# Moving one second-layer group of the feed-forward matmuls behind the next stage's first first-layer group

## What was changed

In each window the second-layer group of chunk 5 of the stage before was issued first, ahead of `ffn1` of chunk 0. It now follows chunk 0, the second network's work of step 0 and the aggregation. Chunks 6 and 7 keep their places behind `ffn1` of chunks 1 and 2. The arithmetic, the buffers and the other engines' programs are the same.

```diff
                 for step in range(MF):
-                    if step == 0 and has(it, k - 1):
-                        ffn2(it, k - 1, MF - LAG2)
                     if has(it, k):
                         ffn1(it, k, step)
                     if step == 0 and l1 and phase == 2:
...
                         aggregate(pts, xs[(k + 1) % SLOTS], agg_ps)
                     if step == 2 and first(it, k) and k == -1:
                         hidden_bias(1)
-                    if 0 < step < LAG2 and has(it, k - 1):
+                    if step < LAG2 and has(it, k - 1):
                         ffn2(it, k - 1, MF - LAG2 + step)
```

## What the kernel has to compute

```python
for l in range(3):
    scores = leaky(si[:, :, None] + sj[:, None, :] + attn_b[l])     # masked
    attn = softmax(scores, axis=-1)
    agg = einsum('bij,bjd->bid', attn, x)
    h = layernorm(x + agg, g1[l], beta1[l])
    ff = gelu(h @ W1[l] + b1[l]) @ W2[l] + b2[l]
    x = layernorm(h + ff, g2[l], beta2[l])
...
h = relu(layernorm(x0 + x))
e = leaky(h @ W.T @ a1 + (h @ W.T @ a2).T)
x = x0 + x + elu(softmax(where(adj == 0, -1e9, e)) @ h)
```

## The kernel as it stood

| | before |
|---|---|
| median of 3 runs | 2466.16 us |
| profiled execution, its own time | 2467.64 us |
| span of that execution | 2465.8 us |
| TensorE (PE) matmul busy | 2400.0 us, 97% |
| VectorE (DVE) busy | 2013.9 us, 82% |
| ScalarE (ACT) busy | 2025.9 us, 82% |
| GpSimd (POOL) busy | 1674.1 us, 68% |
| granted TensorE clock, mean | 0.991 |
| chain that ended last | PE 82%, DVE 6%, ACT 6%, POOL 4% |

### One profiled run, no edit

One profiled execution on the slowest core, in us unless ns is written; L12 is line 12 of the kernel. 1 busy time (PEld: TensorE's weight loads), 2 busy tenths in 40 slices (PEclk: granted clock), 3 DMA queues, 4 the chain that ended last, 5 costly groups with the idle time before them and its releaser, 6 DMA issues.

```text
span 2465.8 us, 48330 instructions
## 1 busy us (share of the span) xinstructions
PE 2400.0 (97%) x16104; PEld 1695.9 (69%) x16104; DVE 2013.9 (82%) x7199; ACT 2025.9 (82%) x4205; POOL 1674.1 (68%) x1610
## 2 busy tenths in 40 slices
PE   5999999999999999999999999999999999999995
PEld 3666767777677767777677776777767776677764
DVE  6777888788878888878887789878888878888867
ACT  4868788888887888788888788878897879887876
POOL 3546676668776787666866678766785768765774
PEclk9999999999999999999999999999999999999997
DMA  6111221113211232112311132212221113211211
GB/s 194 27 35 40 69 56 23 39 44 82 57 39 23 53 86 52 31 39 57 82 35 40 31 78 69 40 27 57 68 67 25 39 44 82 57 35 27 50 43 63
DMA packets 299385, 129.89 MB, mean 53 GB/s; under 512 B 211072, under 2 KB 297856, under 8 KB 299136
## 3 DMA queue, kind: packets, MB, share of 16 engines
q1 hardware_dynamic: 294640, 122.21, 21.0%
q10 hardware_dynamic: 4496, 4.60, 0.6%
HBM read 59.66 MB, written 16.78 MB: 31 GB/s over the span
## 4 chain that ended last, share of the span: by engine, by line
PE 82%; DVE 6%; ACT 6%; POOL 4%; issue 1%; DMA 0%; ACTq 0%; DVEq 0%; POOLq 0%; SPq 0%
PE psY L558 35%; PE psH L542 30%; PE psG L521 6%; PE psG L542 4%; PE psT L515 2%; PE psT L508 2%; PE psG L623 1%; PE psT L623 1%; ACT psH L753 1%; PE psT L510 1%; ACT ghi L753 1%; ACT rr L731 1%; ACT xs L731 1%; POOL rb L1325 1%; POOL xs L1300 1%
## 5 line engine op out<-in xcount | busy, mean ns | idle before, releaser
L558 PE MATMUL psY<-w2h,ghi 128*128 128x256 f16 x3072 | 838.0, 273 | 8.3 <-DVE rr L953 4.4
L558 PE MATMUL psY<-w2l,ghi 128*128 128x256 f16 x3072 | 837.9, 273 | 0.0
L558 PE MATMUL psY<-w2h,glo 128*128 128x256 f16 x3072 | 837.9, 273 | 0.0
L753 ACT ACTIVATE ghi<-psH,b1col 128x512 f16<-128x512 f32 x672 | 463.9, 690 | 312.4 <-PE psH L542 308.8
L943 DVE TENSOR_TENSOR glo<-psH,ghi 128x512 f16<-128x512 f32 x672 | 458.6, 684 | 253.7 <-ACT psH L753 253.6
L542 PE MATMUL psH<-hth,w1h 128*128 128x512 f16 x1344 | 510.4, 380 | 6.1 <-DMA htl<-nhl 5.9
L542 PE MATMUL psH<-htl,w1h 128*128 128x512 f16 x1344 | 510.3, 380 | 0.0
L542 PE MATMUL psH<-hth,w1l 128*128 128x512 f16 x1344 | 510.1, 380 | 0.0
L753 ACT ACTIVATE psH<-psH,b1col 128x512 f32<-128x512 f32 x672 | 444.9, 662 | 0.0
L558 PEld LDWEIGHTS psY<-w2h,ghi 128*128 128x128 f16 x3072 | 300.7, 98 | 105.0 <-DVE glo L943 8.2
L558 PEld LDWEIGHTS psY<-w2l,ghi 128*128 128x128 f16 x3072 | 300.8, 98 | 94.4
(11 more groups left out here) (190 smaller groups left out, 4716.5 us busy)
## 6 DMA issues: line engine op xcount, KB each, us to landing
x<-in_x_dram SPq DMA_DIRECT2D x32, 512.0 KB, 4.9
out_dram<-ob SPq DMA_DIRECT2D x30, 512.0 KB, 2.9
xin<-in_x_dram SPq DMA_DIRECT2D x28, 512.0 KB, 3.6
adj<-in_adj_dram SPq DMA_DIRECT2D x31, 256.0 KB, 3.3
adjin<-in_adj_dram SPq DMA_DIRECT2D x30, 256.0 KB, 4.0
xs<-in_x_dram SPq DMA_DIRECT2D x4, 512.0 KB, 10.5
x<-in_L_gnn_W_dram SPq DMA_DIRECT2D x4, 512.0 KB, 7.4
hth<-nhl SPq DMA_TRANSPOSE x96, 3.2
```

The lines of the kernel that those rows point to most:

```text
L558: last = pe.matmul(psY[b // 2][:, b % 2 * D:(b % 2 + 1) * D], g[:, c, b * P:(b + 1) * P], w[:, l, c, :], start=(c == 0 and n == 0 and b % ...
L753: last = act.activation(dst, bank[:], ACT.Gelu, bias=b1col[:, layer(k), m:m + 1], scale=1.0 / WSCALE)
```

## On the chip

The edit cost 0.7% of the run time.

| | before | after |
|---|---|---|
| median | 2466.14 us | 2483.58 us |
| profiled execution, its own time | 2467.64 us | 2483.09 us |
| span of that execution | 2465.8 us | 2481.3 us |
| PE matmul busy | 2400.0 us | 2404.8 us |
| mean granted TensorE clock | 0.991 | 0.99 |

The ratio is 1.007 with a 95% interval of 1.0055 to 1.0085: slower by 17.4 us, 0.7%. One execution of each kernel (7848 and 3630 us) lies far above the others and is left out of the ratio.

What follows compares the result with a forecast made beforehand. TensorE was taken to bound the kernel, 2400.0 of 2465.8 us busy, so the change could only open or close its waits. The sum was 2466 + 9 + 11 + 1, about 2487 us, range 2471 to 2496 us.

Steps and rivals of the forecast that it cites:

- about 21 us slower, from the turn meeting `pts` too early in all 28 phase 0 windows: Phase 0, second network's turn: reaches TensorE 1.31 us earlier, must wait for VectorE to read pts; 9 plus 11 us.
- nothing but the second network's work and the aggregation comes too early: TensorE's order: first chunk, second network's work and aggregation move 1.31 us earlier; only phase 0's turn named as too early.
- the seven windows in which the turn waits already grow by the full 1.31 us: Phase 0: seven windows already waiting before the turn, 3.4 us in all, each grow by 1.31 us, 9 us together.
- The other 21: Remaining phase 0 windows with a turn: each meets a new wait of 0.53 us for pts, 11 us together.
- `pts` does not come earlier, as ScalarE's queue starts again from the third chunk: ScalarE's queue ahead of pts: restarts at the third hidden chunk, after a 0.15 us wait; that chunk's place is unchanged.
- the score rows of phase 2 meet the end of `pts`, 1 or 2 us: Phase 2: score rows would arrive just when pts ends, worth 1 or 2 us over all.
- nothing gains: TensorE's present waits: none shortened by the earlier aggregation, as VectorE takes its results behind other work.
- The strongest way to the other side: Whole window: ScalarE and VectorE run ahead, pts comes about 1.3 us earlier, new waits and old 3.4 us vanish; 2462 us.

## Looking back

### Why the prediction was right, and where its account fell short

**The main cause.** TensorE is busy in 97% of the span, so any wait that the new order opens is lost time. It opened two, both in phase 0 windows, one behind the other: the first hidden chunk now comes before the low half of its activations, transposed by DMA, has landed (19 windows, 13.0 us shown), and the turn (TensorE's transposing of the second network's probabilities) comes before VectorE has read `pts` out of the shared PSUM bank (10 windows, 6.1 us shown, 3.4 before). Summed over 27 windows each, phase 0 grew by 19.8 us and phase 2 by 1.4, and phase 1 shrank by 5.0; the median went from 2466.1 to 2483.6 us. Keeping the old order in phase 0 windows alone gave 2458.1 us. Moving only the first chunk and holding GpSimd's pass back behind VectorE's low part (the subtraction that makes the low half of the activations), so that neither wait opens, gave 2457.6 us. From that kernel on each cause has its price: with the late low half alone (only the first chunk moved) 2475.0 us, with the early turn alone (the whole change, GpSimd held back) 2478.9 us, with both 2483.6 us. So either costs 17 to 21 us, and the second adds only 5 to 9.

**Forecast: about 21 us slower, from the turn meeting `pts` too early in all 28 phase 0 windows.** The sign, the size and the place held: 17.4 us, with phase 0 windows 19.8 us longer. That the sum came so near is in part luck: half of the cause was missed, two sizes were off in opposite directions, and a gain of 5 us was not seen. The wait named is real and enough by itself for most of the loss: with the other cause removed, the turn waited 28 times, 16.3 us shown, and the kernel took 2478.9 us. But in the changed kernel as it stands it is shown in only 10 windows, for in the others the chunk in front of the turn is already late, and while it waits, `pts` is finished. Two such waits of 0.5 to 0.6 us in series cost little more than one.

**Forecast: nothing but the second network's work and the aggregation comes too early.** This step failed. The first chunk needs both transposed halves. Before the change it began 5.2 us after the low half's transpose was issued, which takes 3.1 us to land; 1.3 us earlier would still have been in time. What was missed is that the transpose itself became 1.5 us later: in the window compared, GpSimd's pass started 0.62 us before VectorE's low part instead of 0.19 us after it, and the low part then took 2.81 us instead of 1.24 us. This happened in 17 of 32 phase 2 windows (GpSimd 0.1 to 0.6 us ahead, the low part 2.8 to 3.4 us long), and once before the change. With only the first chunk moved the kernel took 2475.0 us; no turn waited, and the phase 0 windows were 14.5 us longer than before the change.

**Forecast: the seven windows in which the turn waits already grow by the full 1.31 us, to 1.79 us of wait each, 9 us together.** Wrong in size: the six of them that lie in the sum grew from 26.49 to 26.80 us on average, 1.9 us together. Just ahead of those seven windows ScalarE used to wait for GpSimd's small steps before the second norm; that wait fell from 9.1 us in all to 2.0 us, so `pts` itself came sooner. The rows of that norm on the page, before and after:

```profile
L731 ACT ACTIVATE rr<-rr,ln 128x256 f32<-128x256 f32 x384 | 200.6, 621 | 9.1 <-POOL ln L1254 9.1
```

```profile
L729 ACT ACTIVATE rr<-rr,ln 128x256 f32<-128x256 f32 x384 | 201.0, 626 | 2.0 <-POOL ln L1252 2.0
```

The other 21 were to grow by 0.53 us each; they grew by 0.81 to 0.91 us on average, by their place among the four of an iteration (25.82 to between 26.63 and 26.73), 17.9 us together. A part of that was in the forecast's own rows: the 0.53 us is the distance to the end of `pts`, but in the window that already waited the turn starts 0.15 us after that end (1185.99 against 1184.73 + 1.11). With the early turn alone such a window grew by 0.72 us, from 25.82 to 26.54; the rest is the late first chunk. The two errors nearly cancel in the sum: 9 + 11 us were forecast for phase 0 and 19.8 us were measured.

**Forecast: `pts` does not come earlier, as ScalarE's queue starts again from the third chunk.** Held in the 21 other windows, where `pts` ends 3.58 us after TensorE begins the turn of the first network's probabilities, before and after; and the queue starts again from the second chunk on. In the phase 2 window compared, the gelu of the second chunk starts 16.08 us before TensorE next transposes the first network's probabilities in both kernels, after a wait for TensorE that grew from 1.38 to 2.74 us, and every ScalarE instruction behind it keeps its distance within 0.01 us. The engine that ran ahead was GpSimd, which the prediction did not follow.

**Forecast: the score rows of phase 2 meet the end of `pts`, 1 or 2 us.** Held: phase 2 grew by 1.4 us, and with only the first chunk moved it did not grow.

**Forecast: nothing gains.** Nearly so, but phase 1 lost its old wait for the residual (4.4 us in nine waits to 1.6 in two): every fourth of its windows had been 24.57 us long and fell to between 23.65 and 23.84 us, 5.0 us in all. Every kernel that moved the first chunk in phases 1 and 2 has it. It is the larger part of what makes two of the experiments faster than the kernel before, by 0.3%.

**The strongest way to the other side,** that `pts` comes earlier everywhere and the time falls to 2462 us, came true in the seven windows only: there `pts` came 1.1 to 1.3 us earlier in five and 0.6 us earlier in two, counted from the last turn of the first network's probabilities.

### What to carry to other kernels

When work is issued earlier on the engine that sets the time, list every input of the first piece that moves, the DMA's landing too, with the slack that each has in the trace, and then ask which side engine gets ahead by it and whom that engine will meet. Two late inputs in series hide each other: the view of waits shows only the first, so removing one of them shows the other and not its full price. Here removing the late low half won 4.7 us with the early turn in place and 17.4 us without it. Try the reordering window by window; here the same move was worth minus 5 us in one phase and plus 20 us in another, and the plain whole was a loss where a part was a gain.

### What the hardware showed that was not expected

VectorE's subtraction of two SBUF tensors (128x1024) took 1.23 us alone and 2.8 to 3.4 us when GpSimd had begun a pass over SBUF 0.1 to 0.6 us before. In the window compared it ended 1.08 us after that pass did (1331.57 + 2.81 against 1330.95 + 2.35), as if it had begun its work only then. In the other order it was GpSimd's pass that took 3.27 us instead of 2.35 us. So a shift of 0.8 us between the two engines costs VectorE 1.6 us and gives GpSimd 0.9 us back. A lead of 0.06 us was enough in one window of the changed kernel: the subtraction took 3.37 us. With both starts level in another it took 1.23 us, and GpSimd's pass took 3.44 us. The Trainium skill, page "SBUF — State Buffer", section "Who interferes with whom", says that a VectorE instruction with two SBUF inputs contends with a GpSimd instruction that reads SBUF, that the ports they share are an exclusive lock, and that the order of issue decides who blocks. These traces agree, in both orders; and with GpSimd's pass made to wait for the subtraction, both took their short times, 1.23 and 2.35 us.
